# Three sets of loads on two queues, and the weights' preparation as a layer beside the first front

## The chip, the cores and the metric

The kernel runs on one core of one Trainium2 chip. The metric is the device time of one execution in microseconds. A core has five engines with a queue of instructions each: TensorE (PE; its weight loads are PEld), VectorE (DVE), ScalarE (ACT), GpSimd (POOL) and SyncE (SP), which here only issues transfers. An engine works through its queue in order; an instruction that waits for a semaphore holds all that stand behind it.

## What is computed

The reference is a decoder of two layers with a LayerNorm behind each of its six blocks, on 32 sequences of 128 tokens of 128 numbers:

```python
x = _layernorm(x + _L0_attn_ref(x, W_in, conv_w, conv_b, W_xproj, W_dt, b_dt, A_log, D_param, W_out))  # selective scan
x = _layernorm(x + _L0_xattn_ref(x, ctx, Wq, bq, Wk, bk, Wv, bv, Wo, bo, 1))   # attention in windows of 16
x = _layernorm(x + _L0_ffn_ref(x, gate_w, up_w, up_b, down_w, down_b, sh_up_w, ...))  # 8 experts, best 2, and a shared one
x = _layernorm(x + _L1_attn_ref(x, Wq, bq, Wk, bk, Wv, bv))                    # causal attention
x = _layernorm(x + _L1_xattn_ref(ctx, ctx, x, mask, W_merge, b_merge))         # cross attention, masked
x = _layernorm(x + _L1_ffn_ref(x, w1, b1, w2, b2))                             # quantised two-layer network
```

The scan block is the one with the sequential part. For each of 16 states n it needs `decay = exp(delta * A[n])`, `drive = delta * B[n] * u`, the recurrence `state[t] = decay[t] * state[t-1] + drive[t]`, and the sum over n of `state * C[n]`; `u` comes from a causal convolution of four taps and a Silu, `delta` from a softplus.

The weights have to be prepared once: eight 128x128 weights are turned, w1 and w2 are quantised to -1, 0, 1 by their mean size and turned, those that lead into a LayerNorm are centred, two biases are split into three bf16 parts.

## The kernel before

The 32 sequences go in eight groups of four. The work of one group is cut into layers: `front` (load of x, transposition, convolution, the projections for B, C and delta), `scan` (the 16 states), `gates`, `keys`, `window`, `experts` (which also has the causal attention) and `cross` (cross attention, the quantised network, the output). The layers of different groups run side by side like a pipeline: `run` (L96) goes through passes; the first has only the front of group 0, the next scan 0 with gates 0 and front 1, and so on, until a full pass has all seven; the fronts run out first and then the others, so the last passes have fewer layers.

Each layer is, for each engine, a generator that yields between steps. `SLOTS` (L44) gives for each engine and layer the slots of its steps, and `together` (L81) puts the steps of a pass into the engine's queue in the order of the slots. This order, written out by hand as numbers, is the only thing that sets the order of the layers on an engine. The same table serves every pass, with the layers that a pass has.

Ahead of the first pass stands the setup, written out in each engine's program. SyncE issues the list `loads` (L298) in one go, all on one semaphore, `weights_in`, and behind it the first x, ctx and mask (L340 to L343). POOL fills constants and makes the masks (L364 to L418). VectorE waits for the masks and for every load (L1089, L1090), copies constants, makes w_conv (the input weight times each tap, L1097), w_x3 and the sums for the quantisation, and with `consts_dve` (L1104) lets TensorE start. TensorE turns the eight weights through three PSUM banks, ScalarE copies them out (L825), then come the gate weights and two matmuls for means (L456 to L462). VectorE quantises (L1106 to L1117), centres (L1123 to L1136), copies the turned w1 and w2 (L1138, L1140) and splits the biases (L1142 to L1156). TensorE comes to the first front behind `wq_turned` (L472).

The steps of the front that the prediction names: TensorE turns x (L484), ScalarE copies it to xT (L843), TensorE does the convolution in two halves (L493) with a Silu to `xi` behind each (L852), then the bc matmuls (L499). ScalarE copies their bf16 part (L855), VectorE forms what is left (bc_rest1, L1185), its bf16 part (bc_mid, L1188) and the rest of that (bc_rest2, L1191), ScalarE copies these into bc_next (L867, L869). The dt matmuls (L507), Abs, Relu, Exp and Ln (L859 to L873) give the softplus. VectorE then copies bc_split, forms delta and du (L1197 to L1201), and the first `drive` (L1208) opens the scan. `table` (L813) loads ScalarE's table of functions where the last one loaded was another; EXP_LN, SILU and GELU are in use. The quantiser's scale on VectorE (L1376) waits for `rr` of ScalarE (L1048).

Of the kernel before, what the change touches and what calls it, by code (L numbers as in the profile page):

```python
# [18 lines left out]
P = 128  # L19
# [26 lines left out]
        "scan": (0, 2, 4, 5, 6, 8, 9, 11, 12, 13, 14, 15, 16, 17, 18, 19),  # L46
        "window": (1, 3, 7, 10),
    },
    "pe": {
        "keys": (0, 9),  # L50
        "cross": (1, 3, 19, 23, 28, 79, 84, 85, 89, 91, 102),
        "experts": (2, 6, 10, 11, 22, 31, 33, 38, 41, 54, 57, 68, 72, 76, 77, 80, 83, 88, 95, 98, 99, 100, 110, 111, 112),
        "window": (4, 7, 13, 20, 21, 24, 29, 30, 32, 34, 37, 39, 40, 46, 48, 50, 51, 52, 53, 55, 61, 62, 65, 66, 67, 69,
            70, 75, 78, 86, 87, 90, 92, 94, 97, 101),
        "scan": (5, 8, 12, 15, 16, 25, 26, 35, 36, 43, 44, 47, 49, 56, 58, 63, 64, 71, 73, 81, 82, 93, 96, 103, 104, 105,
            106, 107, 108, 109, 113, 114),
        "gates": (14, 17, 18),
        "front": (27, 42, 45, 59, 60, 74),
    },
    "act": {  # L60
        "cross": (0, 2, 9, 18, 21, 24, 30, 39, 60, 64, 65, 67, 68, 74, 76, 77, 79, 81, 84, 86, 89, 91, 98),
        "experts": (1, 6, 17, 28, 31, 43, 52, 57, 61, 69, 72, 78, 80, 82, 87, 97, 99, 100),
        "keys": (3, 13),
        "scan": (4, 7, 10, 11, 20, 22, 33, 34, 44, 50, 51, 63, 83, 88, 95, 96, 101),
        "window": (5, 8, 16, 19, 25, 26, 27, 29, 32, 35, 36, 37, 38, 40, 45, 46, 47, 48, 53, 55, 56, 59, 62, 66, 70, 71,
            75, 85, 90, 94),
        "gates": (12, 14, 15),
        "front": (23, 41, 42, 49, 54, 58, 73, 92, 93),
    },
    "dve": {  # L70
        "window": (0, 9, 18, 19, 25, 30, 32, 33, 39, 42, 43, 44, 49, 50, 55, 56, 68, 74, 77, 79, 81, 82, 86, 88, 90),
        "scan": (1, 2, 4, 5, 8, 10, 11, 12, 13, 14, 15, 20, 22, 23, 26, 29, 31, 35, 36, 37, 38, 40, 41, 45, 47, 48, 51,
            52, 53, 58, 63, 64, 70, 72, 76, 78, 84, 89, 91, 92, 93, 94, 95, 96, 97, 98, 99, 100, 104),
        "cross": (3, 6, 16, 21, 27, 28, 60, 66, 67, 69, 71, 75, 83, 101, 103),
        "experts": (7, 17, 24, 34, 46, 57, 62, 65, 73, 80, 85, 87, 102, 105),
        "front": (54, 59, 61),
# [14 lines left out]
def unused(g, **where):  # L91

    return iter(())


def run(engine, slots, front, scan, gates, keys, window, experts, cross, begin=lambda: None):  # L96

    def at_once(**layers):
        begin()
        together(slots, layers)  # L100

    at_once(front=front(0, first=True))
# [16 lines left out]
def decoder(nc, x, ctx_in, mask, W_in, conv_w, conv_b, W_xproj, W_dt, b_dt, A_log, D_param, W_out,  # L119
            xWq, xbq, xWk, xbk, xWv, xbv, xWo, xbo, gate_w, up_w, up_b, down_w, down_b, sh_up_w, sh_up_b,  # L120
            sh_down_w, sh_down_b, aWq, abq, aWk, abk, aWv, abv, W_merge, b_merge, w1, b1, w2, b2, out):
    with ExitStack() as stack:
# [172 lines left out]
        def rows(v):  # L295
            return v.rearrange("(o n) -> o n", o=1).broadcast_to([P, v.shape[0]])

        loads = [  # L298
            (w_xi, W_in[:, 0:DI]), (w_res[:], W_in[:, DI:2 * DI]), (cw_row.rearrange("p c k -> p (c k)"), rows(conv_w.rearrange("c o k -> (c o k)"))),
            (cb_col[:], halves(conv_b)), (w_x[:], W_xproj.rearrange("(h p) n -> p h n", p=P)),  # L300
            (w_dt[:], W_dt.rearrange("(h p) n -> p h n", p=P)), (bdt_col[:], halves(b_dt)),
            (a_neg[:], rows(A_log)), (d_col[:], halves(D_param)),
            (w_out[:], W_out.rearrange("(h p) n -> p h n", p=P)),
# [1166 lines left out]
```

## Time and profile before

| | us |
|---|---|
| median of 3 runs (1278.04 to 1280.41) | 1279.81 |
| the profiled execution, its own time | 1277.91 |
| its span, first to last instruction | 1276.4 |
| busy in the span: DVE | 1065.7 (83%) |
| PE | 888.7 (70%) |
| ACT | 809.9 (63%) |
| POOL | 553.4 (43%) |

The profile is of one execution; its times count from the start of the span. A share of the span is a mean over passes that are not alike, so the rows below go by stretches and by the order of time in the first 80 us. In a timeline a row is start, duration, engine, line, operation and tiles; brackets give how long the engine stood idle before it and what ended that. Durations of rows that join several instructions run from the first start to the last end.

### The profile page before, as it was taken

How to read it: one execution, taken by the hardware profiler on the slowest of the kernel's cores; microseconds unless marked ns; L12 is line 12 of the kernel's file. 1: busy time of each engine (PE TensorE's matmuls, PEld its weight loads, DVE VectorE, ACT ScalarE, POOL GpSimd, SP SyncE). 2: the span in 40 equal slices, each digit the busy share in tenths (PEclk: the TensorE clock that was granted, in tenths of full speed). 3: DMA queues.
4: the chain of work that ended last, by engine and by line, in shares of the span. 5: the costliest groups of instructions: out<-in, count | busy, mean ns of one | idle time of the engine just before them, and what ended most of it. 6: DMA issues, size and time to landing. Idle time of an engine off the chain costs nothing. (4 is left out here: it accounts for less than half of the span.)

```text
span 1276.4 us, 15811 instructions
## 1 busy us (share of the span) xinstructions
PE 888.7 (70%) x5648; PEld 425.1 (33%) x5662; DVE 1065.7 (83%) x1505; ACT 809.9 (63%) x1174; POOL 553.4 (43%) x207
## 2 busy tenths in 40 slices
PE   0645378368947995689658984897487867887652
PEld 0311133123423443344323442343233333434241
DVE  2489999788999999999999999999999885555544
ACT  0255266356856797588849874878586764766633
POOL 3058677346633662456244825374527424200000
PEclk9967599578978997799869975999697867988985
DMA  6000000000000000000000000000000000000000
GB/s 149 8 8 1 8 9 2 0 9 9 1 1 8 12 2 0 25 12 1 1 25 10 0 0 16 18 0 0 0 17 12 1 0 9 12 1 11 8 9 9
DMA packets 29289, 13.56 MB, mean 11 GB/s; under 512 B 7512, under 2 KB 28848, under 8 KB 29232
## 3 DMA queue, kind: packets, MB, share of 16 engines
q1 hardware_dynamic: 21840, 10.52, 3.1%
q10 hardware_dynamic: 7392, 2.29, 0.7%
q8 instruction: 34, 0.56, 0.2%
q14 instruction: 23, 0.19, 0.1%
HBM read 10.71 MB, written 2.10 MB: 10 GB/s over the span
## 5 line engine op out<-in xcount | busy, mean ns | idle before, releaser
L429 POOL TENSOR_TENSOR y_sum<-y_sum,read 128x1024 f32<-128x1024 f32 x128 | 466.8, 3647 | 438.5 <-DVE read L1232 437.4
L1219 DVE TENSOR_TENSOR_SCAN state<-decay,drive 128x1024 f32<-128x1024 f32 x128 | 309.0, 2414 | 2.0 <-issue 1.0
L895 ACT ACTIVATE decay<-delta,a_neg 128x1016 f32<-128x1016 f32 x128 | 144.2, 1137 | 68.3 <-DVE state L1219 42.9
L1208 DVE TENSOR_TENSOR drive<-du,b_ps 128x1024 f32<-128x1024 f32 x128 | 155.6, 1215 | 10.5 <-PE b_ps L533 7.9
L816 ACT ACT_TABLE_LOAD x122 | 156.5, 1283 | 2.9 <-PEq L1460 0.8
L1232 DVE TENSOR_TENSOR read<-state,c_ps 128x1024 f32<-128x1024 f32 x128 | 155.3, 1213 | 0.7
L536 PE MATMUL c_ps<-bc_split,sel 96*128 96x512 bf16 x128 | 60.5, 472 | 119.8 <-DVE read L1232 119.6
L438 POOL TENSOR_TENSOR k_heads<-kT,head_mask 128x1280 f32<-128x1280 f32 x32 | 76.6, 2392 | 118.5 <-ACT kT L918 75.7
L687 PE MATMUL two_ps<-x,w_up 128*128 128x512 f32 x128 | 75.0, 669 | 15.9 <-DVE ak L1334 15.9
L536 PEld LDWEIGHTS c_ps<-bc_split,sel 96*128 96x128 bf16 x128 | 13.3, 104 | 187.3 <-DVE read L1232 160.3
L1334 DVE TENSOR_TENSOR ak<-aq,two_ps 128x512 f32<-128x512 f32 x64 | 43.3, 677 | 34.7 <-PE two_ps L692 34.6
L533 PE MATMUL b_ps<-bc_split,sel 96*128 96x512 bf16 x128 | 58.9, 460 | 16.7 <-DVE bc_split L1197 13.1
L982 ACT ACTIVATE aq<-two_ps,up_col 128x512 f32<-128x512 f32 x64 | 44.0, 687 | 39.3 <-PE two_ps L687 39.0
L601 PE MATMUL win_ps<-k_heads,qT 64*32 64x512 f32 x512 | 68.9, 608 | 0.0
L493 PE MATMUL last_ps<-xT,w_conv 128*128 128x512 f32 x128 | 60.9, 621 | 0.7 <-ACT xT L843 0.7
L689 PE MATMUL two_ps<-ak,w_down 128*128 128x512 f32 x112 | 60.2, 621 | 0.0
L1266 DVE TENSOR_REDUCE top<-win_ps 128x8 f32<-128x512 f32 x64 | 43.5, 679 | 17.9 <-PE win_ps L601 17.9
L610 PE MATMUL win_ps<-ident,probs 128*128 128x128 f32 x256 | 41.9, 299 | 23.7 <-ACT probs L947 23.5
L951 ACT ACTIVATE pT<-win_ps 128x512 f32<-128x512 f32 x64 | 37.6, 596 | 28.5 <-PE win_ps L610 27.9
L947 ACT ACTIVATE probs<-probs 128x512 f32<-128x512 f32 x64 | 38.0, 625 | 13.3 <-DVE probs L1268 13.0
L1268 DVE TENSOR_TENSOR probs<-win_ps,top 128x512 f32<-128x512 f32 x64 | 44.3, 692 | 2.2
L610 PEld LDWEIGHTS win_ps<-ident,probs 128*128 128x128 f32 x256 | 31.6, 151 | 41.3 <-ACT probs L947 34.3
(316 smaller groups left out, 1794.8 us busy)
## 6 DMA issues: line engine op xcount, KB each, us to landing
x_in<-in_x SPq DMA_DIRECT2D x8, 256.0 KB, 2.8
ctx_win<-in_ctx SPq DMA_DIRECT2D x8, 256.0 KB, 2.8
out_x<-out_tok SPq DMA_DIRECT2D x8, 256.0 KB, 2.2
ctx_tok<-in_ctx ACTq DMA_DIRECT2D x7, 256.0 KB, 2.9
last_tiles<-in_L_attn_conv_w SPq DMA_DIRECT2D x1, 512.0 KB
w_up<-in_L_ffn_up_w SPq DMA_DIRECT2D x1, 512.0 KB
w_down<-in_L_ffn_down_w SPq DMA_DIRECT2D x1, 512.0 KB
last_tiles<-in_L_ffn_w SPq DMA_DIRECT2D x2, 256.0 KB
```

The source lines that it names most:

```text
L429: pool.tensor_tensor(y_sum[:], y_sum[:], read[:, n % 2], ALU.add).then_inc(sem("y_sum"), 1)
L438: pool.tensor_tensor(k_heads[:], kT[:, b].unsqueeze(1).broadcast_to([P, PAIRS, PAD + L]), head_mask[:].unsqueeze(2).broadcast_to([P, PAIRS ...
L493: mm = pe.matmul(bank[:], w_conv[:, k, h * P:(h + 1) * P], xT[:, :, k:k + L], start=(k == 0), stop=(k == TAPS - 1))
L536: pe.matmul(c_ps[:], sel[:, NS + n], bc_split[:], start=True, stop=True).then_inc(sem("c_ps"), 1)
L601: mm = pe.matmul(win_ps[u][QB * c:QB * c + QB, :], qT[rows_u, b * L + QB * c:b * L + QB * c + QB], k_heads[rows_u, :, QB * c:QB * c + KW], ...
L610: mm = pe.transpose(win_ps[u][:, i * P:(i + 1) * P], probs[:, 2 * pair:2 * pair + 2].rearrange("p h k -> p (h k)"), ident[:])
L687: pe.matmul(two_ps[1][:], w_up[:, i - 1], x2[:], start=True, stop=True).then_inc(sem("up_ps"), 1)
L816: act.preload_act_table_set(name)
L895: act.activation(decay[:, n % 2, :, 1:], delta[:].rearrange("p h (b t) -> p (h b) t", b=NB)[:, :, 1:], ACT.Exp, scale=a_neg[:, n:n + 1]).t ...
L1208: dve.tensor_tensor(drive[:], du[:], b_ps[:].unsqueeze(1).broadcast_to(both), ALU.mult).then_inc(sem("drive"), 1)
L1219: dve.tensor_tensor_scan(state[:, n % 2].rearrange("p h t -> p (h t)"), decay[:, n % 2].rearrange("p s t -> p (s t)"), drive[:].rearrange( ...
L1232: dve.tensor_tensor(read[:, n % 2], state[:, n % 2], c_ps[:].unsqueeze(1).broadcast_to(both), ALU.mult).then_inc(sem("read"), 1)
```

## The change

`loads` is cut in three, on three semaphores. The first set is what the first front needs; it is issued by SyncE behind x of group 0, which now comes first, and by ScalarE. The second set is what the preparation needs, again on both queues. The third, late set (the input weight for the gates, biases of projections, sh_up, w_up, b1, b2) stands on SyncE behind them; ctx and mask follow as before.

POOL makes what the front needs first (the identity, `sel`, zeroed xT) and signals `front_masks`; zeroed `decay` is next, then the rest and the masks as before. VectorE copies identity, centring and `sel` on `front_masks`, waits for the first set, makes w_conv and w_x3 and signals `consts_dve`, which TensorE's first convolution waits for.

All other preparation becomes a layer of its own, `prep`, generators on TensorE, ScalarE and VectorE, that runs beside `front(0)` in the first pass. Their instructions are those of before, except that `dve` numbers its steps with one semaphore, `prep_step`. TensorE and VectorE wait at their start for the masks and the second set. At their ends the three wait for the late set.

`SLOTS` is written anew for all engines but keeps the count of every layer's steps; so the order of steps changes in all passes. In the first pass the order is, on TensorE: front 0 to 2, prep 0 to 2, front 3, prep 3 and 4, front 4 and 5, prep 5. On ScalarE: front 0 and 1, prep 0 to 2, front 2 to 8. On VectorE: prep 0 to 6, front 0, prep 7 to 9, front 1, prep 10, front 2.

`table(EXP_LN)` moves from the start of each pass to its end, and two steps of the cross layer on ScalarE load that table ahead of a wait instead of behind it.

```diff
-    "dve": {
-        "window": (0, 9, 18, 19, 25, 30, 32, 33, 39, 42, 43, 44, 49, 50, 55, 56, 68, 74, 77, 79, 81, 82, 86, 88, 90),
...
+    "dve": {
+        "window": (0, 11, 19, 23, 28, 34, 35, 36, 42, 46, 48, 49, 54, 56, 65, 66, 78, 85, 88, 90, 92, 93, 108, 112, 113),
...
+        "prep": (3, 5, 20, 21, 47, 57, 59, 62, 63, 64, 68),
...
-    at_once(front=front(0, first=True))
+    at_once(front=front(0, first=True), prep=prep())
...
+        front_loads = [
+            (cw_row.rearrange("p c k -> p (c k)"), rows(conv_w.rearrange("c o k -> (c o k)"))),
+            (w_dt[:], W_dt.rearrange("(h p) n -> p h n", p=P)),
+        ]
+        front_loads_act = [
+            (w_xi, W_in[:, 0:DI]), (a_neg[:], rows(A_log)), (w_x[:], W_xproj.rearrange("(h p) n -> p h n", p=P)),
+            (cb_col[:], halves(conv_b)), (bdt_col[:], halves(b_dt)), (d_col[:], halves(D_param)),
+        ]
+        prep_loads = [
+            (w_out[:], W_out.rearrange("(h p) n -> p h n", p=P)), (sh_dn[:], sh_down_w),
...
+        prep_loads_act = [
+            (w1_raw, w1.rearrange("(m p) d -> p m d", p=P)), (w2_raw, w2.rearrange("o (m p) -> o m p", p=P)),
             (raw["xq"], xWq), (raw["xk"], xWk), (raw["xv"], xWv), (raw["xo"], xWo),
             (raw["aq"], aWq), (raw["ak"], aWk), (raw["av"], aWv), (raw["wm"], W_merge),
...
+            (w_down[:], down_w.rearrange("e h d -> h e d")),
         ]
...
         def _(sp):
-            for dst, src in loads:
+            sp.dma_start(x_in[:], x_g[0]).then_inc(sem("x_in"), 16)
+            for dst, src in front_loads:
+                sp.dma_start(dst, src, allow_slow_non_contiguous=True).then_inc(sem("front_in"), 16)
+            for dst, src in prep_loads:
                 sp.dma_start(dst, src, allow_slow_non_contiguous=True).then_inc(sem("weights_in"), 16)
+            for dst, src in late_loads:
+                sp.dma_start(dst, src, allow_slow_non_contiguous=True).then_inc(sem("late_in"), 16)
...
-            pe.wait_ge(sem("masks"), 1)
-            pe.wait_ge(sem("consts_dve"), 1)
-            pe.wait_ge(sem("weights_in"), LOADED)
...
+            pe.wait_ge(sem("front_masks"), 1)
...
+            def prep_layer():
+                pe.wait_ge(sem("masks"), 1)
+                pe.wait_ge(sem("weights_in"), PREP_LOADED)
+                for i, n in enumerate(TRANSPOSED):
+                    if i >= 3:
+                        pe.wait_ge(sem("turned"), i - 2)
+                    pe.transpose(setup_ps[i % 3][:, 0:P], raw[n], ident[:]).then_inc(sem("turn_ps"), 1)
+                yield
...
+                yield
+                pe.wait_ge(sem("wq_turned"), 2)
+                pe.wait_ge(sem("late_in"), LATE_LOADED)
...
+            for dst, src in front_loads_act:
+                act.dma_start(dst, src, allow_slow_non_contiguous=True).then_inc(sem("front_in"), 16)
+            for dst, src in prep_loads_act:
+                act.dma_start(dst, src, allow_slow_non_contiguous=True).then_inc(sem("weights_in"), 16)
             table(EXP_LN)
-            act.wait_ge(sem("weights_in"), LOADED)
-            act.wait_ge(sem("masks"), 1)
+            act.wait_ge(sem("front_in"), FRONT_LOADED)
+            act.wait_ge(sem("front_masks"), 1)
             act.activation(a_neg[:], a_neg[:], ACT.Exp).then_inc(sem("a_exp"), 1)
...
+            def prep_layer():
+                for i, n in enumerate(TRANSPOSED):
+                    if i == len(TRANSPOSED) // 2:
+                        yield
+                    act.wait_ge(sem("turn_ps"), i + 1)
+                    act.activation(wt[n][:], setup_ps[i % 3][:, 0:P], ACT.Copy).then_inc(sem("turned"), 1)
+                yield
+                act.wait_ge(sem("masks"), 1)
+                act.wait_ge(sem("late_in"), LATE_LOADED)
...
+                table(EXP_LN)
                 act.wait_ge(sem("ss2"), g * NB + NB)
                 root_mean_square(2, HID)
...
-            dve.wait_ge(sem("masks"), 1)
-            dve.wait_ge(sem("weights_in"), LOADED)
+            dve.wait_ge(sem("front_masks"), 1)
             dve.tensor_copy(ident_b[:], ident[:])
...
+            dve.wait_ge(sem("front_in"), FRONT_LOADED)
             for k in range(TAPS):
                 dve.tensor_tensor(w_conv[:, k], w_xi, cw_row[:, :, k], ALU.mult)
...
+            def prep_layer():
+                dve.wait_ge(sem("masks"), 1)
+                dve.wait_ge(sem("weights_in"), PREP_LOADED)
...
+                yield
+                dve.wait_ge(sem("w_mean"), 1)
+                dve.tensor_scalar(w_step[:], win_ps[1][:, 0:2], 1.0 / (HID * D), EPS_Q, ALU.mult, ALU.max).then_inc(sem("prep_step"), 1)
...
+                dve.wait_ge(sem("late_in"), LATE_LOADED)
```

## Rows read from the trace of the kernel before

**Rows 1.** Stretches: length, PE, PEld, DVE, ACT, POOL busy, granted clock, DMA share, GB/s.
```profile
0.00:70.20 70.20, 20.91 (x56) 9.86 (x56) 22.26 (x63) 15.75 (x26) 11.21 (x47) 0.98 0.29 72
...
661.60:797.00 135.40, 106.19 (x702) 51.94 (x703) 129.64 (x182) 100.80 (x147) 66.06 (x20) 0.85 0.03 8
```

**Rows 2.** Timeline of SyncE at the start: start us, duration us, line, transfer.
```profile
0.83 0.39 SPq L325 DMA_DIRECT2D last_tiles<-in_L_attn_W_in  x1
...
19.96 0.43 SPq L340 DMA_DIRECT2D x_in<-in_x  x1
...
22.13 1.88 SPq L343 DMA_DIRECT2D ctx_win<-in_ctx  x1
```

**Rows 3.** Stretches of 2 us at the start, columns as in rows 1.
```profile
0.00:2.00 2.00, 0.00 (x0) 0.00 (x0) 0.00 (x0) 1.17 (x1) 1.39 (x13) 1.00 0.03 11
2.00:4.00 2.00, 0.00 (x0) 0.00 (x0) 0.00 (x0) 0.11 (x1) 2.00 (x9) 1.00 0.93 282
4.00:6.00 2.00, 0.00 (x0) 0.00 (x0) 0.00 (x0) 0.00 (x0) 2.00 (x3) 1.00 0.95 249
10.00:12.00 2.00, 0.00 (x0) 0.00 (x0) 0.00 (x0) 0.00 (x0) 1.18 (x6) 1.00 0.25 49
```

**Rows 4.** Timeline of VectorE (DVE) at the start, waits in square brackets.
```profile
25.34 0.23 DVE L1091 CAST ident_b<-ident 128x128 bf16<-128x128 f32 x1 [25.34 <-DMA last_tiles<-in_L_ffn_w]
...
28.13 2.17 DVE L1097 TENSOR_TENSOR w_conv<-last_tiles 128x256 f32<-128x256 f32 x4
30.21 0.41 DVE L1099 COPY w_x<-w_x 128x96 f32<-128x96 f32 x2
...
36.06 0.16 DVE L1106 TENSOR_SCALAR w_step<-win_ps 128x2 f32<-128x2 f32 x1 [4.18 <-PE win_ps L462]
...
41.71 0.28 DVE L1134 TENSOR_SCALAR wt_xo<-wt_xo,w_centre 128x128 f32<-128x128 f32 x1
...
44.72 0.11 DVE L1142 MEMSET rows<- 96x64 uint32 x1
...
47.51 0.28 DVE L1156 CAST bias_split<-last_tiles 32x256 bf16<-32x256 f32 x1
58.77 0.69 DVE L1185 TENSOR_TENSOR resid_scan<-last_ps,bc_next 96x512 f32<-96x512 f32 x1 [10.97 <-ACT bc_next L855]
...
59.95 0.69 DVE L1191 TENSOR_TENSOR squares_scan<-resid_scan,bc_mid 96x512 f32<-96x512 f32 x1
...
70.22 1.22 DVE L1208 TENSOR_TENSOR drive<-du,b_ps 128x1024 f32<-128x1024 f32 x1
```

**Rows 5.** Timeline of TensorE (PE) at the start.
```profile
31.99 0.66 PE L454 MATMUL win_ps<-ident,last_tiles 128*128 128x128 f32 x2 [31.99 <-DVE a_neg L1104]
...
34.70 0.27 PE L456 MATMUL win_ps<-ident,gate_raw 8*128 8x8 f32 x1 [0.37 <-ACT wt_wm L825]
...
46.68 8.69 PE L493 MATMUL last_ps<-xT,w_conv 128*128 128x512 f32 x16 [0.75 <-ACT xT L843]
...
57.94 3.60 PE L507 MATMUL last_ps<-xi,w_dt 128*128 128x512 f32 x8
```

**Rows 6.** Timeline of ScalarE (ACT) at the start.
```profile
0.83 1.28 ACT L816 ACT_TABLE_LOAD   x1 [0.83 <-PEq L1460]
...
46.02 0.60 ACT L843 ACTIVATE xT<-last_ps 128x512 f32<-128x512 f32 x1 [11.38 <-PE last_ps L484]
...
65.87 0.63 ACT L869 ACTIVATE bc_next<-squares_scan 32x512 bf16<-32x512 f32 x1
```

**Rows 7.** Timeline of POOL at the start: its last mask.
```profile
14.37 0.30 POOL L417 TENSOR_SCALAR_AFFINE_SELECT last_tiles<-last_tiles 128x128 f32<-128x128 f32 x1
```

**Rows 8.** The page, part 5: table loads of ScalarE.
```profile
L816 ACT ACT_TABLE_LOAD x122 | 156.5, 1283 | 2.9 <-PEq L1460 0.8
```

**Rows 9.** Waits of VectorE: us in total, times, longest us.
```profile
DVE ak L1334 <- PE two_ps L692: 34.6, 15, 4.8
```

**Rows 10.** The same view: the wait of the quantiser scale.
```profile
DVE peak L1376 <- ACT rr L1048: 12.0, 8, 5.1
```

More of the change, by code:

```diff
@@ L45 @@
     "pool": {
-        "scan": (0, 2, 4, 5, 6, 8, 9, 11, 12, 13, 14, 15, 16, 17, 18, 19),
-        "window": (1, 3, 7, 10),
+        "scan": (0, 2, 3, 5, 6, 8, 9, 11, 12, 13, 14, 15, 16, 17, 18, 19),
+        "window": (1, 4, 7, 10),
     },
     "pe": {
[L50 to L58, printed above, removed]
+        "keys": (0, 12),
+        "cross": (1, 3, 20, 25, 27, 81, 85, 86, 93, 94, 109),
+        "experts": (2, 6, 8, 13, 24, 29, 34, 39, 47, 54, 67, 72, 75, 82, 83, 87, 91, 96, 101, 103, 104, 105, 115, 116, 117),
+        "window": (4, 7, 14, 19, 21, 26, 28, 30, 35, 36, 37, 38, 40, 46, 48, 50, 51, 52, 53, 55, 62, 63, 65, 69, 70, 73,
+            74, 80, 84, 89, 90, 95, 97, 100, 102, 106),
@@ L59 @@
+        "scan": (5, 9, 10, 17, 18, 22, 23, 32, 33, 42, 43, 45, 49, 59, 60, 66, 68, 77, 79, 88, 92, 98, 99, 107, 108, 110,
+            111, 112, 113, 114, 119, 120),
+        "gates": (11, 15, 16),
+        "front": (31, 41, 44, 61, 76, 78),
+        "prep": (56, 57, 58, 64, 71, 118),
     },
     "act": {
-        "cross": (0, 2, 9, 18, 21, 24, 30, 39, 60, 64, 65, 67, 68, 74, 76, 77, 79, 81, 84, 86, 89, 91, 98),
-        "experts": (1, 6, 17, 28, 31, 43, 52, 57, 61, 69, 72, 78, 80, 82, 87, 97, 99, 100),
@@ L63 @@
[L63 to L68, printed above, removed]
+        "cross": (0, 3, 10, 18, 21, 25, 29, 47, 62, 67, 68, 70, 71, 76, 78, 79, 81, 82, 87, 88, 90, 93, 100),
+        "keys": (1, 11),
+        "experts": (2, 6, 16, 26, 31, 45, 56, 60, 65, 72, 75, 80, 84, 86, 89, 99, 101, 103),
@@ L77 @@
+        "prep": (3, 5, 20, 21, 47, 57, 59, 62, 63, 64, 68),
+        "cross": (4, 9, 12, 27, 31, 43, 58, 76, 77, 82, 83, 87, 94, 110, 114),
+        "experts": (8, 22, 29, 40, 53, 69, 73, 79, 84, 91, 97, 99, 111, 116),
+        "front": (61, 67, 71),
     },
@@ L88, in together, with unused, run @@
         assert more == (left[name] > 0), name
-def unused(g, **where):
+def unused(*group, **where):
     return iter(())
-def run(engine, slots, front, scan, gates, keys, window, experts, cross, begin=lambda: None):
+def run(engine, slots, front, scan, gates, keys, window, experts, cross, prep, finish=lambda: None):
     def at_once(**layers):
-        begin()
         together(slots, layers)
-    at_once(front=front(0, first=True))
+        finish()
+    at_once(front=front(0, first=True), prep=prep())
     at_once(scan=scan(0, first=True), gates=gates(0, first=True), front=front(1))
@@ L1071, in cross_layer @@
                     yield
+                table(EXP_LN)
                 act.wait_ge(sem("ss2"), g * NB + NB)
```

246 lines of the change are left out of this document (127 added, 119 removed).

## The prediction

> **What bounds the kernel now.** I read the table of stretches first, cut at the places where one pass of the schedule ends and the next begins. In a full pass (all seven layers side by side, [rows 1], second row) VectorE is busy 129.6 of 135.4 us, ScalarE 100.8 and TensorE 106.2: the pass is VectorE's queue, and what another engine does in it costs nothing while VectorE has its next input. The first row of [rows 1] is the other kind of time: until 70.2 us VectorE is busy 22.3 us and TensorE 20.9. Nothing is full there; one step waits for the next. So the change, which rebuilds this stretch, is to be judged by the chain of waits in it, and what it does to the orders of the later passes by whether VectorE stays fed.
>
> The chain of the first 70 us, read engine by engine: SyncE issues 39 loads in a row, one each 0.49 us (19.13 us from the first to that of x_in, [rows 2]). VectorE's first instruction starts at 25.34 us, released by the last load [rows 4]. It makes w_conv, then TensorE turns eight weights at 31.99 [rows 5], then VectorE quantises and centres weights from 36.06 and splits biases until 47.8 [rows 4]. Only then, at 46.68, do the convolution matmuls of the first front start [rows 5], and at 70.22 the first product of the scan [rows 4], after which VectorE is full. The end of the span moves by what this 70.22 moves, as long as the later passes keep their length.
>
> **Part by part.** The new start of that product, us from the start of the span:
>
> *First set landed: 9.* By the shapes it is x_in 256 KB, conv_w on 128 partitions 512 KB and W_dt 256 KB on SyncE, 171 KB on ScalarE: 1.22 MB. DMA moves next to nothing before 2 us, then 282 and 249 GB/s with its engines over 0.9 busy [rows 3]. Alone at 265 GB/s the set has landed at 6.6. If ScalarE's second set takes half of the engines, SyncE's 1.05 MB takes 7.9 us: 9.9. If it lands only with the whole second set (another 1.9 MB), 13.7. I take 9, near the middle case, because ScalarE's second set is issued behind six other loads.
>
> That there is something to win from order and from two queues is in the row of 10 to 12 us: the DMA engines are 0.25 busy while SyncE issues without a pause [rows 2, 3]; issue is the limit there. The Trainium skill says otherwise of the second queue in "DMA: Bandwidth & Descriptors" (section "Issuing engines are not separate DMA queues"): all issuers share the 16 DMA engines, and a second one saves the issue time only, usually small beside the transfer. The row disagrees with "usually small" for this stretch; where the engines are over 0.9 busy it agrees. By the rule alone one would take 9.9 for 9, and the sum would be 0.9 us later.
>
> *Convolution starts: 12.5 (before 46.68).* VectorE's copies of ident and sel no longer wait for loads but for POOL's ten first instructions, so they run before the set lands. Behind the set lie w_conv and w_x3, 28.13 to 30.62 [rows 4], 2.5 us: 11.5. ScalarE now issues 17 loads (17 x 0.49 = 8.3 us) ahead of its table load, 1.28, and the copy of xT, 0.60 [rows 6]: 11.0 from 0.83. No row shows ScalarE issuing these; the nearest are SyncE's, 0.43 for x_in and 1.88 for ctx_win, the longest [rows 2]. One issue of that length more puts it at 12.5, which I take; 11.0 and three of them, 15.4, are the ends.
>
> *Convolution, both halves:* 8.69 [rows 5] to 21.2. *Turning eight weights, now between the halves' activations:* TensorE 31.99 to 34.70 [rows 5], 2.7, to 23.9. Its weights must have landed by 21.2; with 3.1 MB in all at 265 GB/s this holds by 7 us. ScalarE then stands for the masks (POOL's last one starts at 14.37 [rows 7], and POOL's work is only put in another order) and for the late set, with the second Silu queued behind it; at 23.9 both are past, and the cover is gone only if the late set lands after that. *Gate weights and the two mean matmuls:* 34.70 to 36.06 [rows 4, 5], 1.4, to 25.3.
>
> *VectorE's preparation ahead of the first bc step:* 36.06 to 41.71 [rows 4], 5.65, to 31.0. The bc matmuls run under it. *bc_rest1 and bc_mid:* 58.77 to 59.95, 1.2; the first part, 0.7, ends at 31.7. *Centring and the turned w1, w2,* which stand between the two: 41.71 to 44.72, 3.0; with bc_mid to 35.2. *Bias split, which the new order puts ahead of bc_rest2:* 44.72 to 47.79 [rows 4], 3.1, to 38.3. *bc_rest2:* 0.69 [rows 4], to 39.0. Beside these runs the second dt half, which waits for bc_rest1, with ScalarE's steps behind it: from 59.74 (57.94 and half of 3.60) to ScalarE's bc copy at 65.87 it took 6.1 [rows 5, 6], so from 31.7 it ends at 37.8, covered by 1.2 us.
>
> *From the last bc copy to the first product:* ScalarE 65.87 to VectorE 70.22 [rows 4, 6], 4.35, to 43.3. Nine joins between engines that the pieces don't contain, about 0.05 us each (an estimate: xT ends at 46.62 and its matmul starts at 46.68 [rows 5, 6]): 43.7.
>
> So 70.2 - 43.7 = **26.5 us earlier**. The work is not less, it is laid under the loads and into waits: VectorE's 22.3 busy us stay.
>
> *Orders of the later passes.* Every engine's table of slots is rewritten for all passes. The instructions are the same except ScalarE's table loads: going through the new order by hand gives 124 for 122 [rows 8], both new ones in the pass that has scan, front, keys and window; 2 x 1.28 us on an engine that is not the bound. Moving the table load ahead of a wait in the cross layer and from the start of a pass to its end changes no count. For the rest I take zero: VectorE's idle time in a full pass is 5.8 us at most [rows 1], most of what a better order could give is already taken there, and a worse order has to make VectorE wait. The bounds: four full passes at 2 us better or worse, and the passes with few layers, where VectorE stands empty-handed (one expert's matmul alone kept it waiting 34.6 us in 15 waits over the run, [rows 9]), a few us: together -8 to +8.
>
> *Moved past queues.* x_in moves ahead of 39 loads on SyncE. The first ctx and mask loads stay behind the late set, needed after 70 us. On ScalarE nothing but its own table load stands behind the 17 issues. TensorE's wait for the late set stands ahead of the first scan steps and is long past by then.
>
> Sum against the profiled execution: 1277.9 - 26.5 = 1251.4 us (span 1276.4, 1.5 around it). The median of the three runs, 1279.8, lies 1.9 above it: 1279.8 - 26.5 = **1253**, my prediction.
>
> **The rivals.**
> - *The first set does not come first.* Speaks for it: the same 16 engines serve both queues, and over 0.9 busy they have nothing to spare [rows 3]. The Trainium skill ("DMA: Bandwidth & Descriptors", section "Queues, rings and completion order") says that each engine goes round the queues packet by packet, which is this mechanism. Landing with the second set at 13.7 gives a convolution at 16.2, 3.7 later: 1257. Landing with everything at 25.3 as before gives it at 27.8: 1268.6. Against the last: within one queue x_in, conv_w and W_dt are first.
> - *The new order also feeds VectorE better in the drains.* For it: 4.8 us are lost in one single wait there [rows 9]. If it saves that one wait, 1248. Against: the orders differ by a place or two, and most of those waits are in the length of one expert's chain.
> - *The new order starves VectorE: slower.* Place: the quantiser's scale (VectorE L1376), which waits for ScalarE's rr; VectorE's step moves ahead of the last windows' steps and of two experts, ScalarE's moves behind an expert's Silu. Today it waits 12.0 us in 8, 5.1 at worst [rows 10]. If every pass with a cross layer beside others (six of them) paid 5.1 more, 31 us: 1279.8 - 26.5 + 31 = 1284. It decides from 26.5 / 6 = 4.4 us a pass. Against: in the new order VectorE comes to it behind the third window's attention, which needs ScalarE steps that follow rr.
> - *The preparation only changes places with the front.* If the late set held ScalarE or the second set held TensorE until 25.3, the turning would start 4.1 later than I count: 1257.5. If VectorE did all preparation ahead of bc_rest1, nothing more would be lost, as the sum already has it on the path.
>
> **How the numbers follow.** Forecast as it stands, within its bounds: 0.70. First set late: 0.10, of it 0.03 for the far end. Drains better: 0.10. Preparation held by the loads: 0.05. Slower: 0.03; a loss in the passes that just eats the gain: 0.02. The start alone ranges from a convolution at 11.0 (28 us gained) to 16.2 (22.8): 1252 to 1257. The passes' bounds of 8 us, rarely full, widen this to 1245 to 1263. A measurement of this kernel tells 0.2% (2.6 us) from no change. Faster by more than that 0.95, within it 0.02, slower 0.03.
>
> **What would show it.** Right: first Silu of xi at about 18 us, the eight turned copies at 21 to 24, VectorE's w_step at 25, the first scan product at 44, x_in landed by 6; passes of 134 us as now; ScalarE's table loads 124. Wrong: VectorE's first w_conv after 12 us (the loads), ScalarE's Exp of a_neg after 13 (its issues), a gap ahead of the second Silu (the late set), passes of over 137 us or a larger wait at L1376 (the orders).

## The result, and the profile after

The changed kernel takes 1240.69 us (median of four runs, 1238.56 to 1245.38) against 1279.68 of the kernel before beside it: a ratio of 0.97, 95% interval 0.968 to 0.9719. Forecast were 1253, with 1245 to 1263 as the range: the time lies 4.3 us below its lower end. The profiled execution has a span of 1236.8 us for 1276.4, 39.6 less. The two halves of that are read from VectorE's timeline. The first product of the scan starts at 42.26 instead of 70.22, which is 27.96 (forecast 26.5); the other 11.6 are in the passes behind it, for which the forecast had zero.

The start, VectorE after (start, duration, engine, line, operation, tiles; brackets as before), to be held against [rows 4]:

```profile
3.39 1.91 DVE L1130 CAST ident_b<-ident 128x128 bf16<-128x128 f32 x1 [3.39 <-POOL sel_f L392]
...
9.13 2.19 DVE L1135 TENSOR_TENSOR w_conv<-last_tiles 128x256 f32<-128x256 f32 x4 [1.71 <-DMA d_col<-in_L_attn_D_param]
...
17.24 0.20 DVE L1145 CAST band_b<-last_tiles 128x64 bf16<-128x64 f32 x1 [4.93 <-POOL last_tiles L435]
...
24.41 0.16 DVE L1153 TENSOR_SCALAR w_step<-win_ps 128x2 f32<-128x2 f32 x1 [5.65 <-PE win_ps L487]
...
29.95 0.67 DVE L1242 TENSOR_TENSOR resid_scan<-last_ps,bc_next 96x512 f32<-96x512 f32 x1
...
33.52 0.40 DVE L1245 CAST bc_mid<-resid_scan 96x512 bf16<-96x512 f32 x1
...
36.67 0.29 DVE L1212 CAST bias_split<-last_tiles 32x256 bf16<-32x256 f32 x1
37.19 0.69 DVE L1248 TENSOR_TENSOR squares_scan<-resid_scan,bc_mid 96x512 f32<-96x512 f32 x1 [0.23 <-issue]
...
42.26 1.22 DVE L1265 TENSOR_TENSOR drive<-du,b_ps 128x1024 f32<-128x1024 f32 x1
```

What is to be seen: w_conv waits for the first set alone, `d_col` the last of it, until 9.13. `w_step` comes at 24.41, behind the turned weights and the two mean matmuls, and bc_rest1, bc_mid and bc_rest2 stand 3.6 us apart with the preparation between them. w_conv starts 19.0 us earlier than before (28.13 in [rows 4]), and from there to the first product it is 33.1 us where it was 42.1: so of the 28.0 us 19.0 lie ahead of w_conv (the first set lands earlier, and VectorE's copies of constants are done by then), and 9.0 behind it, where the preparation now stands beside the front. TensorE after, the same columns, against [rows 5]:

```profile
12.73 8.78 PE L520 MATMUL last_ps<-xT,w_conv 128*128 128x512 f32 x16 [6.53 <-ACT xT L879]
21.35 0.38 PE L477 MATMUL win_ps<-ident,last_tiles 128*128 128x128 f32 x2
...
30.67 1.98 PE L534 MATMUL last_ps<-xi,w_dt 128*128 128x512 f32 x4 [0.72 <-DVE resid_scan L1242]
```

ScalarE after, against [rows 6]; ACTq is its queue issuing a load:

```profile
0.83 0.45 ACTq L847 DMA_DIRECT2D last_tiles<-in_L_attn_W_in  x1
...
10.10 0.46 ACTq L849 DMA_DIRECT2D w_down<-in_L_ffn_down_w  x1
10.59 1.28 ACT L843 ACT_TABLE_LOAD   x1 [10.59 <-issue]
...
12.01 0.58 ACT L879 ACTIVATE xT<-last_ps 128x512 f32<-128x512 f32 x1
...
18.12 0.69 ACT L888 ACTIVATE xi<-last_ps,cb_col 128x512 f32<-128x512 f32 x1 [4.22 <-PE last_ps L520]
...
23.39 0.68 ACT L888 ACTIVATE xi<-last_ps,cb_col 128x512 f32<-128x512 f32 x1
...
37.91 0.62 ACT L905 ACTIVATE bc_next<-squares_scan 32x512 bf16<-32x512 f32 x1 [0.93 <-DVE squares_scan L1248]
```

TensorE's convolution starts behind ScalarE's xT, and xT behind ScalarE's own 17 issues, which end at 10.56; x had landed at 5.1, the first set at 9.1.

The passes, as table of stretches: the start to the first product, and the full pass that answers to the second row of [rows 1] (length, PE, PEld, DVE, ACT, POOL busy, granted clock, DMA share, GB/s):

```profile
0.00:42.26 42.26, 19.37 (x56) 8.50 (x56) 23.72 (x63) 15.26 (x26) 13.70 (x47) 0.93 0.46 119
634.40:767.60 133.20, 106.09 (x704) 52.06 (x705) 126.69 (x182) 100.47 (x148) 68.05 (x20) 0.86 0.03 8
```

The full pass is 133.2 us long for 135.4, VectorE busy 126.7 in it for 129.6. TensorE's granted clock is not the same in all passes, so three more are shown. Before, the second full pass, and the one behind the full ones:

```profile
527.42:661.61 134.19, 104.08 (x707) 50.26 (x708) 129.78 (x182) 100.81 (x147) 66.02 (x20) 0.88 0.03 9
...
931.16:1069.92 138.76, 102.62 (x671) 50.30 (x672) 125.78 (x177) 92.83 (x135) 66.06 (x20) 0.77 0.03 7
```

After, the one behind the full ones:

```profile
900.82:1035.14 134.32, 97.03 (x670) 46.77 (x671) 122.80 (x176) 91.09 (x134) 68.08 (x20) 0.83 0.03 7
```

From one end of a scan to the next (the starts of y_sum<-y_sum,g_res, L1242 before, L1299 after) the passes compare so:

| pass | before, us | after, us |
|---|---|---|
| first product to first end | 80.9 | 82.6 |
| second, third | 115.6, 127.4 | 117.3, 125.7 |
| four full ones | 133.3, 134.2, 135.4, 134.2 | 133.2, 133.3, 133.2, 133.2 |
| the one after | 138.76 | 134.32 |
| from there to the end | 206.48 | 201.66 |

The waits of VectorE that answer to [rows 9, 10] (us in total, times, longest):

```profile
DVE ak L1391 <- PE two_ps L719: 30.5, 19, 5.2
...
DVE peak L1433 <- ACT rr L1086: 7.6, 6, 4.1
```

ScalarE's table loads, for [rows 8], 124 as forecast (count, us in total, mean ns, and the idle time before):

```profile
L843 ACT ACT_TABLE_LOAD x124 | 159.1, 1283 | 12.8 <-issue 10.6
```

One group of VectorE's changed its mean without changing its work: the subtraction of the row maximum in the cross layer. Before, in the groups by line (count, us in total, mean ns, idle time):

```profile
L1169 DVE TENSOR_TENSOR last_tiles<-last_tiles,cross_top 128x512 f32<-128x512 f32 x8 | 14.1, 1758 | 0.3
```

The same group after:

```profile
L1226 DVE TENSOR_TENSOR last_tiles<-last_tiles,cross_top 128x512 f32<-128x512 f32 x8 | 5.5, 692 | 0.3
```

0.69 us each after; before, five of the eight took 2.35 to 2.44. This looked like the cause of the shorter passes; one_swap and swap_back test it.

### The profile page after: what moved, and what is told of

It is laid out like the page before. It is cut to its first block and busy times, and to the rows that moved or that the text cites. A ratio compares the mean times of both kernels' runs of the same rounds, so it can differ in the third digit from the quotient of the medians.

```text
span 1236.8 us, 15819 instructions
## 1 busy us (share of the span) xinstructions
PE 889.5 (72%) x5648; PEld 425.9 (34%) x5662; DVE 1047.8 (85%) x1505; ACT 812.5 (66%) x1178; POOL 566.8 (46%) x207
## 5 line engine op out<-in xcount | busy, mean ns | idle before, releaser
L447 POOL TENSOR_TENSOR y_sum<-y_sum,read 128x1024 f32<-128x1024 f32 x128 | 479.4, 3745 | 417.0 <-DVE read L1289 415.9
L1276 DVE TENSOR_TENSOR_SCAN state<-decay,drive 128x1024 f32<-128x1024 f32 x128 | 302.8, 2365 | 8.9 <-issue 6.9
L843 ACT ACT_TABLE_LOAD x124 | 159.1, 1283 | 12.8 <-issue 10.6
L714 PE MATMUL two_ps<-x,w_up 128*128 128x512 f32 x128 | 71.5, 641 | 5.3 <-DVE ak L1391 5.3
L1020 ACT ACTIVATE aq<-two_ps,up_col 128x512 f32<-128x512 f32 x64 | 44.0, 688 | 35.5 <-PE two_ps L714 35.2
L637 PE MATMUL win_ps<-ident,probs 128*128 128x128 f32 x256 | 40.5, 286 | 15.4 <-ACT probs L985 15.3
L619 PE MATMUL win_ps<-wt_xv,ctxT 128*64 128x128 f32 x512 | 43.9, 295 | 0.0
```

The lines of the kernel that those rows point to most:

```text
L447: pool.tensor_tensor(y_sum[:], y_sum[:], read[:, n % 2], ALU.add).then_inc(sem("y_sum"), 1)
L637: mm = pe.transpose(win_ps[u][:, i * P:(i + 1) * P], probs[:, 2 * pair:2 * pair + 2].rearrange("p h k -> p (h k)"), ident[:])
L714: pe.matmul(two_ps[1][:], w_up[:, i - 1], x2[:], start=True, stop=True).then_inc(sem("up_ps"), 1)
L843: act.preload_act_table_set(name)
L1276: dve.tensor_tensor_scan(state[:, n % 2].rearrange("p h t -> p (h t)"), decay[:, n % 2].rearrange("p s t -> p (s t)"), drive[:].rearrange( ...
```

## The experiments

All runs compute the whole reference. Each ratio is to the kernel before on the same chip, and so are differences in us where it is said.

**start_only and orders_only: the two halves apart.** start_only has the new start with the orders of before in all later passes (and the earlier table loads of the cross layer); orders_only has the setup of before and the new orders, with the two earlier table loads in the cross layer.

start_only, against the changed kernel (the numbers of before in all other lines of `SLOTS`; a slot with a fraction puts a step between two others):

```diff
-        "prep": (56, 57, 58, 64, 71, 118),
+        "prep": (45.01, 45.02, 45.03, 59.01, 59.02, 74.01),
...
-        "prep": (39, 40, 41),
+        "prep": (41.01, 41.02, 41.03),
...
-        "prep": (3, 5, 20, 21, 47, 57, 59, 62, 63, 64, 68),
+        "prep": (-0.99, -0.98, -0.97, -0.96, -0.95, -0.94, -0.93, 54.01, 54.02, 54.03, 59.01),
```

orders_only, against the kernel before (and `SLOTS` of the changed kernel, without prep):

```diff
+                table(EXP_LN)
                 act.wait_ge(sem("ss1"), g + 1)
...
+                table(EXP_LN)
                 act.wait_ge(sem("ss2"), g * NB + NB)
```

> The changed kernel's start (three sets, two queues, preparation beside the first front in the same order as in the change) with the order of the kernel before in every later pass. Theory: the change is two parts that add up, 28.0 us from the start (first scan product at 42.3 in place of 70.2) and 11.6 us from the new orders of the passes. Then this kernel has the first product at 42.3, full passes of 134 to 135 us as before, and about 1279.7 - 28.0 = 1251.7 us. Rival: the later passes are shorter because of the start (another phase between the engines), and the new orders do nothing: then about 1240.7.

> The start of the kernel before, with the new orders in every pass (and the two early table loads of the cross layer that come with them). Theory: 1279.7 - 11.6 = 1268.1 us, first product still at 70.2, full passes of 133.2, the subtraction of the cross scores on VectorE at 0.69 us in all eight groups in place of 2.4 us in five. Rival: 1279.7, nothing.

Measured: start_only 1252.78 us, 0.979 (0.9765 to 0.9815), with the first product at 42.35 and later passes as before (full ones 133.4, 134.0, 135.4, 134.1, the one after 138.7). orders_only 1266.12 us, 0.9899 (0.9867 to 0.9931), first product at 70.63 and the passes of the changed kernel (the last three full ones 133.4, 133.2, 133.2, the one after 134.3). Against the kernel before beside them (1278.93) the start is worth 26.2 us (24 to 30 by the interval) and the orders 12.8 (9 to 17); together 39.0, what the whole change is worth. The start alone lands on the forecast; the miss is in the orders.

**one_swap: the subtraction moved by one place.** In the kernel before, VectorE's first expert step goes ahead of the cross layer's subtraction, as in the new order; nothing else moves.

```diff
-        "cross": (3, 6, 16, 21, 27, 28, 60, 66, 67, 69, 71, 75, 83, 101, 103),
-        "experts": (7, 17, 24, 34, 46, 57, 62, 65, 73, 80, 85, 87, 102, 105),
+        "cross": (3, 7, 16, 21, 27, 28, 60, 66, 67, 69, 71, 75, 83, 101, 103),
+        "experts": (6, 17, 24, 34, 46, 57, 62, 65, 73, 80, 85, 87, 102, 105),
```

> The kernel before with one exchange in VectorE's order and nothing else: the first expert's product ahead of the cross layer's second step (maximum and subtraction). Theory: in the order of before the subtraction starts 0.5 us behind a sum of POOL and takes 2.4 us instead of 0.69, ending with POOL's instruction; behind the expert's product it doesn't meet it. If each of the five stretched subtractions (1.7 us) shortens its pass, 1279.7 - 8.6 = 1271. Rival: VectorE gets idle elsewhere in the pass what it saves here, since the full passes of the changed kernel are 1.3 us shorter on average with 3.0 us less busy VectorE: 1279.7 - 2 to -5, about 1276. Second rival: the next instruction meets POOL's sum instead, 1279.7.

Measured: 1281.58 us for 1278.93 beside it, 1.0025 (1.0013 to 1.0037): no gain, rather a quarter of a per cent lost. The subtraction takes 0.69 in all groups, and the time is back as a wait. VectorE's waits for the expert's matmul in one_swap (us in total, times, longest):

```profile
DVE ak L1324 <- PE two_ps L682: 49.8, 21, 6.0
```

Before it was 34.6 in 15 waits [rows 9]. In each full pass a wait of 2.4 to 2.7 us that was not there before now stands ahead of `ak`; the 1.66 saved are gone and 0.7 to 1.0 more. The profiled execution is the second longest of ten (1287.12 us) and had more passes at a low clock; at a like clock a full pass is 0.1 to 0.3 us longer than before (134.30 for 134.19 at 0.88, 135.65 at 0.84 for 135.40 at 0.85). All three expectations were too low. VectorE had spent in the stretched subtraction a time in which it would have stood anyway.

**act_new and pe_old: one engine's order out of step.** act_new is start_only with ScalarE's new order; pe_old is the changed kernel with TensorE's old one.

Of the tables exchanged, the line of the cross layer stands for the rest. act_new, against start_only:

```diff
-        "cross": (0, 2, 9, 18, 21, 24, 30, 39, 60, 64, 65, 67, 68, 74, 76, 77, 79, 81, 84, 86, 89, 91, 98),
+        "cross": (0, 3, 10, 18, 21, 25, 29, 47, 62, 67, 68, 70, 71, 76, 78, 79, 81, 82, 87, 88, 90, 93, 100),
```

pe_old, against the changed kernel:

```diff
-        "cross": (1, 3, 20, 25, 27, 81, 85, 86, 93, 94, 109),
+        "cross": (1, 3, 19, 23, 28, 79, 84, 85, 89, 91, 102),
```

> start_only (1252.8 us) with ScalarE's orders taken from the change, TensorE's, VectorE's and POOL's as before. In the later passes only this engine's order differs from start_only, so it is the first rung of a ladder: old orders, ScalarE new, then VectorE and POOL new too, then all (1240.7). Theory: VectorE's own order is what stretches its subtraction beside POOL, but the exchange of one step alone gave nothing, so no engine's order wins alone: 1252.8 +- 2. Rival: the gain is ScalarE's (steps that stood ahead of their input): 1245 or less.

> The changed kernel with TensorE's orders of the passes as before, the rest as in the change: second rung of the ladder. Theory: TensorE's order is the one that lets an expert's product and the matmuls behind it come early enough for the new order of VectorE; with TensorE as before VectorE waits for them as in the exchanged kernel (2.5 us a pass), and most of the gain is gone: about 1250. Rival: the gain is VectorE's and ScalarE's, TensorE is idle a fifth of a pass anyway: 1241 to 1243.

Measured: act_new 1288.52 us, 1.0061 (1.0045 to 1.0078); pe_old 1280.62 us, 1.0014 (0.9998 to 1.0031). By the differences to the kernel before on the same chip, act_new is 35.6 over start_only and pe_old 40.5 over the changed kernel; all four expectations were too low by 30 us or more. Full passes are 138 to 141 us long in both, at a granted clock of 0.85 to 0.90, so the clock isn't the reason. The wait of VectorE that grew is another in each. In act_new:

```profile
DVE attT L1368 <- ACT comb_split L995: 32.6, 8, 5.0
```

In pe_old:

```profile
DVE drive L1257 <- PE b_ps L552: 32.2, 13, 5.4
```

attT on ScalarE's combination: 1.1 us in one wait in start_only. drive on TensorE's product: 8.9 us in the changed kernel. So ScalarE's new order brings nothing without the others, and the others bring nothing without TensorE's: a table has to fit the others, and one out of step costs three times what all of them bring together. ScalarE's or VectorE's old order in the changed kernel, and TensorE's or VectorE's new one in start_only, have no run: with these the engines would wait for each other in a circle. POOL's order by itself has no run either.

**one_queue: the second queue taken back.** All loads on SyncE, in the same three sets, ScalarE's former part of the second set ahead of the rest of it; ScalarE issues none.

```diff
-            for dst, src in front_loads:
+            for dst, src in front_loads + front_loads_act:
                 sp.dma_start(dst, src, allow_slow_non_contiguous=True).then_inc(sem("front_in"), 16)
-            for dst, src in prep_loads:
+            for dst, src in prep_loads_act + prep_loads:
...
-            for dst, src in front_loads_act:
-                act.dma_start(dst, src, allow_slow_non_contiguous=True).then_inc(sem("front_in"), 16)
```

> The changed kernel with all loads on SyncE: x, the first set, the second (its weights first), the late set, and ScalarE issues none at the start. Theory (what counts is the order of the loads, and ScalarE's 17 issues hold xT back until 12.0): the first set's eight loads are issued by 5, landed by about 9, xT is ready at 6, the convolution starts about 11.7 instead of 12.7; the second set lands by 18, in time; first product at about 41.5, time 1240.7 - 1 = 1239.7. Rival (the second queue is what brings the sets early): first set landed 2 us later, second set only at 20 to 22, the convolution at 14, first product at 44 to 45, 1243.

Measured: 1240.12 us, 0.9715 (0.9683 to 0.9748): the same as with two queues. ScalarE's timeline in one_queue:

```profile
8.51 0.58 ACT L875 ACTIVATE xT<-last_ps 128x512 f32<-128x512 f32 x1
...
24.55 0.69 ACT L884 ACTIVATE xi<-last_ps,cb_col 128x512 f32<-128x512 f32 x1 [2.36 <-DMA b_row<-in_L_ffn_b]
```

xT comes 3.5 us earlier than in the changed kernel (8.51 for 12.01) and the convolution 1.76 (10.97 for 12.73), but the second Silu, queued behind ScalarE's wait for the late set, stands 2.36 us for `b_row`. The first product is at 41.87 for 42.26. A second issuer was not what moved the first set forward, which lets w_conv start at 8.38 here for 9.13; the order in the queue was.

**start2 and start2_one: another first pass.** VectorE splits the biases while it waits for the turned weights (these instructions move up and count on a semaphore of their own), bc_rest1 goes ahead of the sums for centring, TensorE's first dt half ahead of turning w1 and w2, and ScalarE's wait for the late set goes behind its last step of the front. start2_one has all loads on SyncE besides, by the edit of one_queue.

```diff
-        "prep": (56, 57, 58, 64, 71, 118),
+        "prep": (44.01, 44.02, 44.03, 76.01, 76.02, 78.01),
...
-        "prep": (39, 40, 41),
+        "prep": (34.01, 34.02, 96.01),
...
-        "prep": (3, 5, 20, 21, 47, 57, 59, 62, 63, 64, 68),
+        "prep": (-0.99, -0.98, -0.97, -0.96, -0.95, 61.01, 61.02, 61.03, 67.01, 67.02, 67.03, 67.04),
```

> The changed kernel with another order in the first pass alone: VectorE splits the biases while it waits for the mean of the weights, takes bc_rest1 ahead of the gate weights and the sums; TensorE does the first dt half ahead of turning w1 and w2; ScalarE waits for the late set at the pass's end. Theory: the chain from w_step (24.4) to the first product is VectorE's 11.7 us of preparation plus its three bc steps; 3.1 us of it move into a stand of 5.7 us, so the first product comes at 39.3 in place of 42.3, and 1240.7 - 3 = 1237.7 us. Rival: ScalarE's chain from the dt matmuls to the logarithm is as long (covered by 0.9 us only), and the product comes at 41.4: 1239.8.

> start2 with all loads on SyncE's queue, the first set first. Theory: with one queue the convolution started at 11.0 in place of 12.7, and what was won was lost in ScalarE's stand for the late set (2.4 us), which no longer lies on the path here: first product at 37.6, 1.7 earlier than start2, about 1236 us. Rival: the second set, landed at 17.7 with one queue, holds VectorE's sums of w1 and w2 and the split of the biases, and the time is that of start2.

Measured: start2 1233.44 us, 0.9635 (0.9619 to 0.9651), first product at 39.05. start2_one 1230.95 us, 0.9622 (0.9602 to 0.9642), first product at 37.47; its interval lies below that of the changed kernel, run twice (0.968 to 0.9719, and 0.9678 to 0.9715). By its median it is the fastest version here, not told apart from start2. From one profiled execution to the other start2 is 3.2 us shorter than the changed kernel (spans 1233.6 and 1236.8), what its first product is earlier, and each pass behind is the same to 0.1 us; the medians lie 7.2 apart, and what the profiles don't explain of that is less than executions of one kernel differ by (1230.28 to 1243.65 in swap_back, below). VectorE's timeline in start2_one:

```profile
8.10 2.21 DVE L1123 TENSOR_TENSOR w_conv<-last_tiles 128x256 f32<-128x256 f32 x4 [0.54 <-DMA d_col<-in_L_attn_D_param]
...
22.22 0.28 DVE L1154 CAST bias_split<-last_tiles 32x256 bf16<-32x256 f32 x1
...
25.43 0.68 DVE L1231 TENSOR_TENSOR resid_scan<-last_ps,bc_next 96x512 f32<-96x512 f32 x1
...
37.47 1.22 DVE L1254 TENSOR_TENSOR drive<-du,b_ps 128x1024 f32<-128x1024 f32 x1
```

The bias split ends at 22.5 in VectorE's stand for the turned weights; in the changed kernel it ended at 36.96, on the path. With the late set's wait out of the way, one queue is now ahead by 1.58 us at the first product, where in one_queue it was by 0.39.

**swap_back and after_again: the subtraction put back.** The changed kernel with the two places of one_swap exchanged back, and the changed kernel once more beside it.

```diff
-        "cross": (4, 9, 12, 27, 31, 43, 58, 76, 77, 82, 83, 87, 94, 110, 114),
-        "experts": (8, 22, 29, 40, 53, 69, 73, 79, 84, 91, 97, 99, 111, 116),
+        "cross": (4, 8, 12, 27, 31, 43, 58, 76, 77, 82, 83, 87, 94, 110, 114),
+        "experts": (9, 22, 29, 40, 53, 69, 73, 79, 84, 91, 97, 99, 111, 116),
```

> The changed kernel with one place of VectorE's table put back: in each pass the subtraction of the cross layer stands again ahead of the quantiser step of the first expert pair, and POOL's sum of the scan meets it. Theory A, the stretch of this subtraction was the main part of what the new orders gave back: it takes 2.35 us for 0.69 in five to eight of the eight groups again, nothing absorbs it, and the time is 1240.7 + 8 to 13 = 1249 to 1254. Rival B, the gain comes from how the four orders fit together and this stretch is one of several things that fit: the stretch comes back, but VectorE's wait for the expert's matmul (1.1 to 1.6 us in each full pass behind the subtraction) goes in exchange, and the time is 1241 to 1244, full passes within 0.5 us of 133.2.

> The changed kernel once more, beside the one above on the same chip, as its measure: 1240.7 if nothing but the edit separates the two (1238 to 1245 were its runs so far).

Measured: swap_back 1237.56 us, 0.9672 (0.9645 to 0.9698); after_again 1238.66 us, 0.9696 (0.9678 to 0.9715): the same. And yet the subtraction is slow again, 14.1 us in its eight groups as in the kernel before. The full pass of swap_back, in the table of stretches, which answers to that of the changed kernel above:

```profile
631.72:764.97 133.25, 107.03 (x706) 51.98 (x705) 128.25 (x183) 100.54 (x148) 68.02 (x20) 0.86 0.03 8
```

The subtraction in that pass, in VectorE's timeline, and `ak` behind it, now without a wait:

```profile
640.00 2.42 DVE L1218 TENSOR_TENSOR last_tiles<-last_tiles,cross_top 128x512 f32<-128x512 f32 x1
642.34 0.67 DVE L1383 TENSOR_TENSOR ak<-aq,two_ps 128x512 f32<-128x512 f32 x1
```

Theory A falls: VectorE is busy 1.6 us more and the pass is as long as it was (133.25 for 133.20). What the subtraction takes, the wait for `two_ps` behind it gives (1.16 us in the changed kernel's pass, none here, and a shorter one for the next x, 1.09 for 1.42).

after_again showed something else by the way. Two full passes of it, the same order of work, in the table of stretches (the clock before the last two columns):

```profile
508.87:641.47 132.60, 103.82 (x705) 51.21 (x705) 126.44 (x183) 100.38 (x148) 68.05 (x20) 0.88 0.03 9
773.81:904.45 130.64, 102.67 (x708) 50.78 (x707) 125.29 (x183) 100.33 (x148) 69.98 (x20) 0.90 0.03 7
```

At a granted clock of 0.90 of full speed (a mean over its two levels, 2.4 and 1.2 GHz) the pass takes 130.6 us, at 0.86 133.2 (above): TensorE is 3.4 us less busy and the pass 2.6 shorter. The second pass of the same execution was 7.7 us longer (125.0 from end to end for 117.3), at a clock of 0.69 for 0.70, and the two spans end 1.4 apart. What lengthened it isn't shown; with the new orders (the changed kernel, after_again, orders_only, one_queue, start2, start2_one, swap_back) this pass took 113.0 to 125.0 us, with the old ones (the kernel before, start_only, one_swap) 115.6 to 120.7, so its share of a difference says little.

The granted clock is thus a rival for the gain of the orders, and the kept profiles settle it in part. In the full passes it isn't the cause: at 0.88 they take 134.2 us before (the second full one, above) and 132.6 with the new orders (after_again), and at 0.86 the new ones still take 133.2. In the pass behind them the clock goes with the order: 0.77 and 138.7 to 140.2 us in the three profiles with the old ones, 0.82 to 0.84 and 129.8 to 134.3 in the seven with the new; TensorE is 102.6 us busy before and 97.0 after with the same work. Whether the shorter pass or the higher clock comes first isn't shown. The last stretch took 206.5 and 206.2 us with the old orders (before, start_only, both at 0.83) and 199.2 to 205.5 with the new ones, at 0.82 to 0.86; at 0.83 it is 204.0 (orders_only and one_queue). So of its 4.8 us some 2.4 are there at a like clock.

## Why the prediction was right in part, and where it failed

*The start: right within 1.5 us, by the steps named.* First set landed 9 (9.1 measured). Convolution 12.5 (12.73), with ScalarE's issues as the reason, as forecast: they took until 10.56. Both halves to 21.2 (21.5). Turning to 23.9 (23.5). `w_step` 25.3 (24.41). bc_rest1 31.0 to 31.7 (29.95 to 30.62). bc_mid to 35.2 (33.92). Bias split to 38.3 (36.96). bc_rest2 to 39.0 (37.88). First product 43.7 (42.26). Of the 1.4 us, 0.9 come from `w_step`, which came that much earlier (the turning and the means took 2.9 us behind the second half, 4.1 were counted, and the convolution ended 0.3 later), and 0.4 are the joins that the sum added and that didn't show. The first set's 9 was in part luck: it was a choice between 6.6, 9.9 and 13.7, all worked out from volumes, and in one_queue, where that set is alone in front, w_conv started at 8.38 all the same, as the set's last load, `d_col` of 1 KB, was issued at 4.83 and took 3.5 us to land. The late set was past when ScalarE came to it, as forecast; in one_queue, where it is issued later, it is not, and holds the second Silu for 2.36.

*The reason for it: half right.* "There is something to win from order and from two queues": order yes, the second queue no (one_queue, start2_one). ScalarE's 17 issues delayed xT by 3.5 us, and what the second queue gave, it took back there. The Trainium skill has the ground of it in "DMA: Bandwidth & Descriptors", section "Issuing engines are not separate DMA queues": all issuers share the same DMA engines. The forecast set that aside on the strength of one row; the runs side with the Trainium skill, with 1240.1 us on one queue and 1240.7 on two.

*The orders of the later passes: here the prediction failed.* The step: "For the rest I take zero: VectorE's idle time in a full pass is 5.8 us at most [rows 1], most of what a better order could give is already taken there", with bounds of -8 to +8. Measured: -11.6 in the profile, -12.8 in orders_only and -12.8 between start_only and the changed kernel, each by its difference to the kernel before on the same chip. By the table of passes, 4.1 of the 11.6 are in the four full passes, 4.4 in the one after, 4.8 in what follows it, and the first three give 1.7 back. The 4.4 or more recur in every run with the new orders; the 4.8 would be 0.7 to 7.3 with other runs' profiles, and the 1.7 is within the scatter of those passes.

Two readings behind that zero were wrong. First, "busy" was taken for work: up to 1.7 us of VectorE's time in a full pass was an instruction that stood still beside POOL. Second, and more, "the pass is VectorE's queue" was wrong: swap_back adds 1.6 us of VectorE's time to a pass and it gets no longer, one_swap takes as much away and it gets no shorter, and after_again's full passes are shorter where TensorE's clock is higher. What fits all three is a pass that is a ring of engines handing on to each other, with several links close to their limit at once. This is a reading and not shown: which links they are wasn't measured. And the bounds had no room for the passes with few layers: four full passes at 2 us are 8 already, and the "few us" of the others, which come on top, are not in "-8 to +8". Those others gave 9.2 in this profile.

*The rivals.* That the drains gain was a rival, at 1248, by one wait of 4.8 us saved among those of [rows 9]. The mechanism is there. VectorE's waits for the expert's matmul from the last scan's end to the end of the span, in the kernel before:

```profile
DVE ak L1334 <- PE two_ps L692: 29.2, 12, 4.8
```

And in the changed kernel:

```profile
DVE ak L1391 <- PE two_ps L719: 21.8, 11, 5.2
```

They are 7.4 us less, and the stretch is 4.8 shorter in these two profiles, some 2.4 at a like clock. "The new order starves VectorE" didn't happen: the wait at the quantiser's scale fell from 12.0 to 7.6. "First set late" and "preparation held" didn't either.

*What stays open.* Which of the many exchanged places carries the 11.6 us isn't settled. It is shown that it is the orders and not the start (nor the two earlier table loads of the cross layer alone, which start_only has too), that ScalarE's or TensorE's table out of step costs 36 to 41 us, and that the stretched subtraction is not it.

## What to carry to other kernels

When a kernel's order of work is rewritten for all engines at once, don't price it by the idle time of the busiest one: compare pass by pass, and take as bound what the passes with waits could lose, all of them, not one line's. An instruction whose mean is over what its shape takes elsewhere is a wait in disguise; move it by one place and see whether the time goes or only changes its name. In a startup, put what the first step needs first in the queue before giving issues to an engine that has the next step to do.

## What the runs showed of the hardware

VectorE and POOL held each other up. The kernel before shows it. POOL's timeline, its sum in the scan:

```profile
401.77 2.35 POOL L429 TENSOR_TENSOR y_sum<-y_sum,read 128x1024 f32<-128x1024 f32 x1 [10.75 <-DVE read L1232]
```

VectorE's timeline, the subtraction that started meanwhile:

```profile
402.32 2.35 DVE L1169 TENSOR_TENSOR last_tiles<-last_tiles,cross_top 128x512 f32<-128x512 f32 x1
```

Alone the subtraction takes 0.69; here it ends 0.55 us after POOL's sum does. The Trainium skill has this in "SBUF — State Buffer", section "Who interferes with whom": a VectorE instruction with two inputs in SBUF, as this one has, contends with a GpSimd instruction that reads SBUF, and the one that starts first holds the shared pair of ports to its end while the other waits. The rows agree. It goes the other way round too, and more often: in the kernel before, VectorE's recurrence runs from 427.38 to 429.66, POOL's sum, started at 427.54, takes 4.29 us for 2.35 and ends 2.17 behind it; 4.27 is the median of the 128 sums. In the changed kernel's start, casts of VectorE stand beside POOL's fills: `ident_b` takes 1.91 us for 0.23 [rows 4], and POOL's fill of a tile 2.42 for 0.20 before. That they hold each other up there is read from the overlap alone. POOL's timeline after:

```profile
5.15 2.42 POOL L398 MEMSET last_tiles<- 128x128 f32 x1
```

And a fill of that shape before:

```profile
1.10 0.20 POOL L366 MEMSET last_tiles<- 128x128 f32 x1
```

It cost nothing, as VectorE stood until 9.13 for the loads, and POOL's masks, which ended at 17.2, had VectorE wait 4.93 us where it would have waited for the turned weights anyway. And an issue of a load took 0.45 to 1.19 us on ScalarE, 0.57 on a mean (17 in 9.7 us), for a mean of 0.49 on SyncE [rows 2].
